# A four-layer graph network kernel: the last layer's phase, its tables and its scatter rebuilt

## The diff under test

`x2` and `y` rows lie side by side in one table `xy_d`; layer 1's dense pass writes the `x2` half with a zero `y` half. The key table in SBUF is replaced by a small broadcast load per step (`load_keys`) from rows that the table setup writes to DRAM, and it is so in all edge phases. The pass for the batch-norm statistics also gathers the `x2|y` rows of the edges' other ends and stores them in step order into `edge_d`. The last phase then reads one `edge_d` block a step, does two dense groups per iteration (`half_step`), makes the segment sums already turned, with the layer norm's scale folded into `S`, and keeps the result rows in `X4` in SBUF. GpSimd scatters them inside the phase, once the dense groups up to a count per step are written. Buffers of earlier phases are released before.

The diff, cut to its core; for the last phase only added lines are shown.

```diff
     qe_d = dram("qe_d", [C, F])
-    xyd_d = dram("xyd_d", [C, 2 * F])
-    x4_d = dram("x4_d", [C, F])
-    x2_d = dram("x2_d", [N, F])
-    y_d = dram("y_d", [N, F])
+    edge_d = dram("edge_d", [C, 4 * F])
+    xy_d = dram("xy_d", [2 * N, F])
+    node_xy = xy_d.rearrange("(n c) f -> n (c f)", c=2)
+    x2_rows, y_rows = node_xy[:, 0:F], node_xy[:, F:2 * F]
+    keys_dst = dram("keys_dst", [T, 128])
+    keys_src = dram("keys_src", [T, 128])
...
+                    sp.dma_start(group(xy_groups, s, NF), X2Z[0:P, b, :, :]).then_inc(x_out.sem(b), 16)
...
             setup_dma.close(64)
-        make_tables(by_s, by_src["key"], by_src["other"], by_src["w"])
...
-        key_q = sb("key_q", [128, T, 128])
-        QC = 6 if T % 6 == 0 else 2
-        TC = T // QC
-
-        def load_key_q(sp, key):
-            dst_b = bass.AP(key.tensor, key.offset + 1, [[0, 128], [EPT, T], [1, EPT]])
-            for c in range(QC):
-                sp.dma_start(key_q[:, c * TC:(c + 1) * TC, 1:128].bitcast(i32), dst_b[:, c * TC:(c + 1) * TC, :]) \
...
+        make_tables(by_s, by_src["key"], by_src["other"], by_src["w"], keys_src)
...
+        def load_keys(sp, s, b, q):
+
+            if begun(s - UNROLL):
+                sp.wait_ge(same_made.sem, same_made.at(s - UNROLL))
+                sp.sem_inc(sp_fence, 1)
+            sp.dma_start(KQ[:, b, :, :].rearrange("p j c -> p (j c)"), key_rows[0][q].partition_broadcast(128)) \
+                .then_inc(keys_in.sem(b), 16)
...
+                for s, b in steps_at(k, r, 3, NS):
+                    load_keys(sp, s, b, s)
...
+        gathered.open(J), stored.open(1)
+        with ExitStack() as ph:
+            GXY = sb("GXY", [128, GD, J, 2 * F], fp32, ph)
             with nc.Block() as block:
                 @block.sync
...
-                            if begun(s - 4):
-                                sp.wait_ge(p_t.sem, p_t.at(s - 4))
+                    for n in range(max(ND4, 2 * (NS + 4))):
+                        if n < ND4:
+                            b, P = n % 4, rows4(n)
+                            if n >= 4:
+                                sp.wait_ge(p_t.sem, p_t.at(n - 4))
                                 sp.sem_inc(sp_fence, 1)
-                            sp.dma_start(yb[0:P, b], group(y4, s, NF4)) \
-                                .then_inc(y_in.sem(b), 16)
-                    drive(sp, ND4, [(emit, 0, (0, ND4), (UNROLL, NF4))])
+                            sp.dma_start(yb[0:P, b], group(y4, n, NF4)).then_inc(y_in.sem(b), 16)
+                        s = n // 2 - 3
+                        if n % 2 and 0 <= s < NS:
+                            sp.wait_ge(gathered.sem(s), gathered.at(s, s))
+                            sp.sem_inc(sp_fence, 1)
+                            sp.dma_start(edge_v[s][:, :, 0:2 * F], GXY[:, s % GD, :, :]).then_inc(stored.sem(s), 16)
+                    for s in range(NS - GD, NS):
+                        sp.wait_ge(stored.sem(s), stored.at(s, s))
+
+                @block.gpsimd
+                def _(pool):
+                    for s in range(NS):
+                        if s >= GD:
+                            pool.wait_ge(stored.sem(s), stored.at(s - GD, s))
+                            pool.sem_inc(pool_fence, 1)
+                        for j in range(J):
+                            pool.indirect_dma_start(
+                                GXY[:, s % GD, j, :], None, node_xy,
+                                bass.IndirectOffsetOnAxis(ap=by_s.other[:, J * s + j:J * s + j + 1], axis=0)) \
...
 
                 @block.vector
                 def _(dve):
...
+        edge_mem.close()
+        X4 = sb("X4", [128, T, F])
...
+        XYB = sb("XYB", [128, ND8, J4, 2 * F])
+
...
...
+        def l3_dve_sums(dve):
+            def emit(k, r):
+                for s, b in steps_at(k, r, 8, NS):
+                    sums_ready(dve, s)
+                    if begun(s - 2):
+                        dve.wait_ge(prod_b_ps.sem, prod_b_ps.at(s - 2))
+                    dve.tensor_copy(hT[:, b % 2, :], E3[:, 0:W]).then_inc(turned_b_sb.sem, 1)
+                for s, b in steps_at(k, r, 9, NS):
+                    dve.wait_ge(prod_b_ps.sem, prod_b_ps.at(s))
+                    dve.tensor_tensor(X4[:, bass.ds(J * s, J), :], X4[:, bass.ds(J * s, J), :], jview(E4[:, 0:W]),
+                                      ALU.add).then_inc(prod_b_sb.sem, 1)
+            return emit
+
+        def l3_dve_rows(dve):
+            def emit(k, r):
+                for s, b in steps_at(k, r, 7, NS):
+                    dve.wait_ge(rooted.sem, rooted.at(s))
+                    dve.reciprocal(ers[0][:, b % 2], ers[0][:, b % 2]).then_inc(ln2_made.sem, 1)
+                    dve.wait_ge(ln2_made.sem, ln2_made.at(s, 1))
+                    if begun(s - 2):
+                        dve.wait_ge(same_made.sem, same_made.at(s - 2))
+                    dve.tensor_tensor(wr[:, b % 2], ers[0][:, b % 2], by_s.w[:, bass.ds(J * s, J)], ALU.mult) \
+                        .then_inc(ln2_made.sem, 1)
+                    dve.wait_ge(ln2_made.sem, ln2_made.at(s, 2))
+                    dve.memset(wr[0:1, b % 2], 1.0).then_inc(ln2_made.sem, 1)
+                    if begun(s - 2):
+                        dve.wait_ge(turned_b_sb.sem, turned_b_sb.at(s - 2))
+                    if begun(s - 2):
+                        dve.wait_ge(carried.sem, carried.at(s - 2))
+                    for j in range(J):
+                        last = dve.tensor_scalar(M[:, b % 2, j, 0:F], EX[:, b, j, :], emv[0][:, b % 2, j, 0:1], 0.0,
+                                                 ALU.subtract, ALU.max)
+                    last.then_inc(msg_made.sem, 1)
+                    dve.wait_ge(ln2_made.sem, ln2_made.at(s))
+                    dve.wait_ge(keys_in.sem(b), keys_in.at(s, b))
+                    for j in range(J):
...
+        def l3_sp(sp):
+            def emit(k, r):
+                for s, b in steps_at(k, r, 2, NS):
+                    if begun(s - 4):
+                        sp.wait_ge(prod_sb.sem, prod_sb.at(s - 4))
...
+                    sp.dma_start(EDGE[:, b], edge_v[s]).then_inc(fetched.sem(b), 16)
+                for s, b in steps_at(k, r, 5, NS):
+                    load_keys(sp, s, b, s)
+            return emit
+
...
+        def sum_tile(pe, s, b, j):
+
+            if not (isinstance(s, int) and J * s + j == 0):
+                pe.wait_ge(carried.sem, carried.at(s, j))
+            pe.matmul(E3[0:1, W + j * F:W + (j + 1) * F], S[:, b % 2, j, 0:1], M[:, b % 2, j, 0:F],
+                      start=True, stop=True)
+            pe.matmul(E3[:, j * 128:(j + 1) * 128], M[:, b % 2, j, 0:F], S[:, b % 2, j, :], start=True, stop=True) \
+                .then_inc(sum_ps.sem, 1)
+
+        def carry_row(act, s, b, j):
+
+            if not (isinstance(s, int) and J * s + j == T - 1):
+                act.wait_ge(sum_ps.sem, sum_ps.at(s, j + 1))
+                nb, nj = (b % 2, j + 1) if j + 1 < J else ((b + 1) % 2, 0)
+                if nj == 0:
+                    act.wait_ge(msg_made.sem, msg_made.at(s + 1))
+                act.activation(M[0:1, nb, nj, 0:F], E3[0:1, W + j * F:W + (j + 1) * F], ACT.Copy) \
+                    .then_inc(carried.sem, 1)
...
+        def l3_pe_turn(pe):
+            def emit(k, r):
+                for s, b in steps_at(k, r, 8, NS):
+                    pe.wait_ge(same_made.sem, same_made.at(s))
+                    pe.wait_ge(msg_made.sem, msg_made.at(s))
+                    if begun(s - 1):
+                        pe.wait_ge(turned_b_sb.sem, turned_b_sb.at(s - 1))
+                    for j in range(J - 1):
+                        sum_tile(pe, s, b, j)
+                for s, b in steps_at(k, r, 3, NS):
+                    pe.wait_ge(fetched.sem(b), fetched.at(s, b))
+                    if begun(s - 1):
+                        pe.wait_ge(turned_sb.sem, turned_sb.at(s - 1))
+                    for i in range(2):
...
...
...
+        def place_rows(pool):
+            for s in range(NS):
+                groups = pool.value_load(group_i[0:1, s:s + 1], min_val=1, max_val=ND4)
+                pool.wait_ge(prod_b_sb.sem, prod_b_sb.at(s))
+                pool.sem_inc(pool_fence, 1)
+                pool.wait_ge(written.sem, groups)
+                pool.sem_inc(pool_fence, 1)
+                for j in range(J):
+                    t = J * s + j
+                    pool.indirect_dma_start(
+                        out, bass.IndirectOffsetOnAxis(ap=by_s.key_s[:, t:t + 1], axis=0), X4[:, t, :], None,
+                        bounds_check=N - 1, oob_is_err=False).then_inc(scattered.sem(s), 16)
+            for s in range(NS - UNROLL, NS):
+                pool.wait_ge(scattered.sem(s), scattered.at(s, s))
+
+        scattered.open(J)
+        ND_IT = -(-(ND4 + 10) // 2)
+        edge_span = ((0, NS + LAG + 1), (-(-(LAG + UNROLL) // UNROLL) * UNROLL, NS))
+        dense_span = ((0, ND_IT), (3 * UNROLL, NF4 // 2 // UNROLL * UNROLL))
```

(184 more changed lines are left out.)

484 lines of the change are left out of this document (157 added, 327 removed).

## The computation

```python
# layer 2: h = relu(layernorm(x)); then, with N = 100000
h = (1.0 + eps) * h + segment_sum(h[col], row)
h = relu(batchnorm(h @ w1 + b1))        # "y" is h @ w1 before its norm
h = relu(batchnorm(h @ w2 + b2))
x3 = x2 + h
# layer 3
h = relu(layernorm(x3))
out = x3 + segment_sum(edge_weight[:, None] * (h @ W)[dst], src)
```

## The kernel as it stood

| | before |
| --- | --- |
| time, median of 3 runs | 8391.22 us (8390.41 to 8399.44) |
| the profiled execution: its span | 8377.1 us |
| busy: TensorE / VectorE / ScalarE / GpSimd | 61% / 62% / 44% / 37% |
| DMA | 826.34 MB, 99 GB/s over the span |
| time with TensorE idle at the end of layer 2 and of the kernel (slices 30 and 40 of 40, 209 us each) | 0 tenths busy in both |

### One profiled run, no edit

How to read it: one execution, slowest core, us unless ns; L and a number is a source line. 1 busy time by engine, 2 the same in 40 slices (tenths; PEclk the granted TensorE clock), 3 DMA queues, 4 the chain that set the end, 5 groups by cost and what they waited for, 6 DMA issues and landing times. The chain is left out here.

```text
span 8377.1 us, 152229 instructions
## 1 busy us (share of the span) xinstructions
PE 5069.9 (61%) x21858; PEld 3407.0 (41%) x21858; DVE 5226.7 (62%) x21598; ACT 3682.3 (44%) x9150; POOL 3094.2 (37%) x3183
## 2 busy tenths in 40 slices
PE   6776777623388777755553666888707765555650
PEld 3554445411266555533332444444304443334430
DVE  7888888845466577778874888888704433333320
ACT  2554345513333355555553666555404443333540
POOL 1222474247666522245552554000071132232117
PEclk9999999955599999955555666555558878777985
DMA  1222222232254333333336333322235533333672
GB/s 48 74 74 65 43 67 72 69 111 78 73 89 90 85 92 91 91 75 81 82 75 120 106 106 104 95 93 93 91 96 161 158 118 115 110 116 111 198 243 90
DMA packets 1135820, 826.34 MB, mean 99 GB/s; under 512 B 184971, under 2 KB 1046057, under 8 KB 1135708
## 3 DMA queue, kind: packets, MB, share of 16 engines
q1 hardware_dynamic: 1034460, 686.90, 28.0%
q0 software_dynamic: 101248, 138.28, 7.8%
HBM read 519.05 MB, written 311.42 MB: 99 GB/s over the span
## 5 line engine op out<-in xcount | busy, mean ns | idle before, releaser
L766 PE MATMUL bank<-M,S 128*128 128x128 f32 (+2 forms) x1980 | 663.8, 432 | 589.3 <-DVE OUT L1160 302.5
L460 ACT ACTIVATE dense_mem<-dense_mem,dnm,drs 128x128 f32<-128x128 f32 x1564 | 686.6, 486 | 521.1 <-DVE dnm L445 521.1
L766 PEld LDWEIGHTS bank<-M,S 128*128 128x128 f32 x1980 | 452.4, 278 | 836.5 <-issue 444.2
L1043 POOL DMA_INDIRECT sorted_d<-row,place_i x392 | 376.8, 961 | 892.2 <-DVE place_i L1011 836.3
L681 PE MATMUL bank<-dense_mem,w 128*128 128x256 f32 (+1 forms) x782 | 465.7, 698 | 285.3 <-DVE dense_mem L621 265.7
L778 ACT ACTIVATE M<-bank 1x128 f32<-1x128 f32 (+2 forms) x985 | 259.1, 263 | 780.3 <-PE bank L766 536.3
L743 POOL DMA_INDIRECT G<-in_x_dram,idx x396 | 373.4, 943 | 591.9 <-DVE XE L1439 471.6
L2278 POOL DMA_INDIRECT XE<-x_d,idx x198 | 186.7, 943 | 1080.0 <-ACT h L460 749.9
L455 ACT ACTIVATE drs<-dmv,ln_eps 128x2 f32<-128x2 f32 (+1 forms) x782 | 229.9, 294 | 727.7 <-DVE dmv L433 726.1
L743 POOL DMA_INDIRECT G<-a_d,idx x396 | 405.5, 1024 | 390.2 <-issue 315.1
L1974 POOL DMA_INDIRECT y_d<-OUT,idx x198 | 194.7, 983 | 907.6 <-DMA OUT<-xyd_d 861.0
(11 more groups left out here) (267 smaller groups left out, 14984.6 us busy)
## 6 DMA issues: line engine op xcount, KB each, us to landing
dense_mem<-y_d SPq DMA_DIRECT2D x390, 256.0 KB, 3.1
dense_mem<-in_x_dram SPq DMA_DIRECT2D x390, 128.0 KB
x_d<-dense_mem SPq DMA_DIRECT2D x390, 128.0 KB
dense_mem<-x_d SPq DMA_DIRECT2D x390, 128.0 KB
y_d<-dense_mem SPq DMA_DIRECT2D x390, 128.0 KB, 1.7
dense_mem<-x_d SPq DMA_DIRECT2D x195, 256.0 KB
out_dram<-ystat_mem SPq DMA_DIRECT2D x195, 256.0 KB, 4.2
a_d<-OUT SPq DMA_DIRECT2D x198, 128.0 KB, 2.0
```

The lines of the kernel that those rows point to most:

```text
L460: last = act.activation(dest[0:P, j, :], X[0:P, j, :], ACT.Relu, bias=nm[0:P, j:j + 1], scale=rs[0:P, j:j + 1])
L766: pe.matmul(SS4[:, j, 0:width], S[:, b % 2, j, :], M[:, b % 2, j, 0:width], start=True, stop=True) \
L1043: pool.indirect_dma_start(out_rows, bass.IndirectOffsetOnAxis(ap=place_i[:, b, :], axis=0), row[:, b, :], None) \
```

## Measured

Run time went down by 10.3%.

| | before | after |
| --- | --- | --- |
| time, median | 8390.81 us (8390.19 to 8399.44) | 7533.76 us (7522.30 to 7537.80) |
| ratio, 95% interval | | 0.897 (0.8959 to 0.8981) |
| span of the profiled execution | 8377.1 us | 7536.1 us |
| batch-norm pass, first transpose to that of the last phase | 6328.7 to 6612.0 | 6332.3 to 6665.6 |
| last phase with its scatter, first transpose to the end | 1765.1 us | 870.5 us |

Windows of the kernel after: the batch-norm pass and the last phase; they answer to the first two rows.

What follows compares the result with a forecast made beforehand. In the last phase no engine is full while edge steps run; a loop through the gather buffers sets the step. The sum 8391 - 750 (last phase) + 100 (batch-norm pass) - 115 (key loads) gives about 7,625 us; predicted 7,620, range 7,450 to 7,820.

Steps and rivals of the forecast that it cites:

- The last phase: Dense groups, edge steps and scatter at the kernel's end: 1,765 us before, 109 steps take 1,000 us after, 750 less.
- The gathers stood in the loop that set an edge step: Last phase: steps of 12.5 us go round through the gather buffers, as GpSimd waits 645 us on ScalarE's `h`.
- 15 us for its end: End of the last phase: the last scatter rows take 15 us after 109 steps of 1,000 us.
- its picture: Last phase: TensorE has 3.9 us for two dense groups and about 4 us for the edge step; step about 9.3 us.
- The batch-norm pass: Pass before the last phase, about 260 us: 52 MB more gather and store traffic makes it 360, so 100 more.
- the limit of 305 GB/s: Batch-norm pass: DMA at 305 GB/s gives about 340 us, with small packets 360.
- The key tables: Two whole-table key loads of 62 us each go, for a small hidden load per step: 115 us less.
- The other phases: Doubled x2 writes fall in phases that DMA doesn't bound: 0 to 30 us more.
- The way in which it could have been slower: Last phase: in-order stops, TensorE at half clock, a step of 17 us, time near 8,460 us; chance of slower 0.03.

## Review

### Why the prediction was right

The forecast was 7,620 us within 7,450 to 7,820; 7533.8 was measured. The gain lies in the last phase (the dense groups beside the edge steps, with the scatter of the result rows): 895 us of it went, more than the whole gain. Its main cause is that the edge step no longer gathers its rows: that alone was worth some 400 us. Three parts carry the 895 us.

1. The gathers stood in the loop that set an edge step. The forecast said so from GpSimd's wait of 645 us for ScalarE's `h`, the result that frees a gather buffer. With only the gathers and their index copies replaced by block loads of as many bytes in the kernel before, the step fell from 12.44 to 8.57 us and the kernel took 409 us less. This is the largest part.

2. The scatter of the result rows was a stretch of its own, from 8113 us to the end. With only the scatter moved back behind the phase, the new kernel took 7800 us, some 250 more than 7534, and its step stayed at 8.4. The forecast left 15 us for its end; the last store starts 10 us before the end of the execution.

3. Two dense groups beside each edge step leave none over. Before, some 97 ran alone at 2.56 us each, about 250 us. By subtraction, if the parts add up, the rest of the 895 us is 895 - 391 (what block loads alone took off, from the first store of the `y` scatter to that of the last) - 251, about 253 us, and agrees with that. This part was not measured cleanly: with one group per iteration, four buffers and a later load the kernel took 7985 us, of which some 125 are left-over groups that ran slower than before, for a cause that stays open. That run showed what the forecast had wrong in its picture: the second group costs the step nothing. With one group a step took 9.3 us, with two 8.4. VectorE works for 2.3 to 2.8 us between two pieces of TensorE's work either way; the second group fills part of that time. TensorE's granted clock is 1.00 with it and 0.86 without, and the batch products of an edge step took 595 ns at the median with it and 1057 without. That the clock makes the 0.9 us is argued from these rows.

The terms that were mis-sized:

- The last phase: 750 us less forecast, 895 measured. Of the 145 us between, 92 are the step, 9.3 us forecast and 8.37 measured: TensorE's work was summed to 3.9 + 4 us and is 7.2 (171.96 busy us in 200 at full clock), and 1.4 us were left for waits between engines, where 1.2 are seen. The rest is the count: the forecast took 109 full steps and 15 us for the last stores, about 1,015 us; measured are 98 step distances and 51 us at the two ends of the phase, 870.5.
- The batch-norm pass, which took over the gathers: 100 us more forecast, 50 measured. The step that failed was the limit of 305 GB/s, taken from the dense groups alone at a DMA share of 0.98; with the 512-byte reads and the 1 KB gathers together the queues moved 340 GB/s.
- The key tables, loaded whole twice before and now by a small load per step: 115 us less forecast, some 120 measured, which is right.
- The other phases: 0 to 30 us more forecast, for the doubled `x2` writes, and nothing of it put into the sum. The phases up to layer 2 took 26 us more. Layer 2's phase took another 98 us, and not for the writes: this cost the forecast did not have. VectorE stood 4.2 us at the top of every turn of that loop, and 116 packets of instructions were moved there instead of 15. Sixty-four empty instructions ahead of the loop took the stalls away and the kernel to 7454.7 us; 128 did not. The Trainium skill, page "Runtime: NRT & Kernel Launch", section "Instruction fetch mechanics", says that a taken branch to a target outside the two pages held must fetch it first. The stalls at the top of each turn agree with it. The 256 instructions that the Trainium skill gives for a page there don't by themselves explain these two runs: with 128 more, half such a page, the stall stayed, and with 64 it went.

The sum is closer than its terms, by luck: 145 us (last phase), 50 (pass) and 5 (key loads) of error went one way, 124 (the other phases, put at nothing in the sum) the other. What is left is 76 us between the traces, and 92 against the measured time.

The way in which it could have been slower, engines stopping each other in order until a step takes 17 us, did not come in the change. But with one dense group per iteration and four buffers for the dense rows a step took 16.2 us and the kernel 8664; with only the dense load moved two iterations later it was 9.3 us and 7985. One load that waited at the head of SyncE's queue was enough.

### What to carry to other kernels

When a step is set by one transfer in its loop, take that transfer to a stage whose queues have room (here the pass, which got 50 us longer) and let the step read a plain block; then try other work in the waits that remain. Here it cost the step nothing and TensorE's granted clock was 1.00 with it. Compare the same work's start in both traces phase by phase: here a phase whose arithmetic had not changed lost 98 us, and a new wait on "issue" at a loop's top together with more packets on the instruction queue told why. Try more than one shift before an address theory is dropped.

### What the hardware showed that was not expected

- VectorE's loop of layer 2 stands 4.2 us a turn or 0.4, by its place alone: 12 stalls of 49.9 us in all over 400 us, with about five packets of 8 KB fetched per turn (116 packets, 0.95 MB, in some 25 turns). Shifts of 0 and 128 empty instructions stall, 64 doesn't. A place that repeats every 128 instructions would fit; two shifts don't show it.
- Indirect stores of 128 rows from SBUF run at 1.28 us each alone, with or without loads between them: GpSimd's own 0.98 us and 0.3 us between two (198 in 254 us).
- DMA moved 340 GB/s in a mixed stretch (6400 to 6500 us of the kernel after), against 305 where block traffic alone already showed a share of 0.98.
